# TensorE products split into 128 by 64 tiles, and one shared row instead of two, in a spectral convolution block

## The diff under test

The mixture, the pixels, the spectrum and the convolution's pairs are each written as two products with 64 output partitions instead of one with 128. The mixture now contracts over all 128 partitions, with a weight matrix that has zeros in the half of the other row. `SHARED_ROW` goes from 6 to 7, so in a shared strip TensorE takes three rows of the lower four where it took two, and VectorE one row where it took two. The second readings for the statistics of the later images stand in strips 3 to 13 instead of 3 to 21.

```diff
--- before.py
+++ after.py
@@ -43,7 +43,7 @@
 
 
 EARLY_STATS = (X_RING + 2, X_RING + 10)
-SLOTS_STATS = {0: (19, 20, 21), 1: (22, 23), 2: (24, 25), 3: (26,), 5: (27,), 9: (28,), 13: (29,), 17: (30,), 21: (31,)}
+SLOTS_STATS = {0: (19, 20, 21), 1: (22, 23), 2: (24, 25), 3: (26,), 4: (27,), 5: (28,), 6: (29,), 9: (30,), 13: (31,)}
 FIRST_SIGNS = (SIGN_LEAD + 1) // 2
 WEIGHT_LOADS = 8
 
@@ -55,7 +55,7 @@
 
 FOURTH_TAP = 5
 
-SHARED_ROW = 6
+SHARED_ROW = 7
 SHARED_STRIPS = N - CONV_LEAD - 3
 SHARED_TAPS = (1, 4, 7)
 A_TAPS = tuple(3 * dy + dx for dx in range(PE_COLUMNS, 3) for dy in range(3))
@@ -202,7 +202,8 @@
         blocks = sb("blocks", [128, QUAD])
         w_band_sb = sb("w_band_sb", [128, 12])
         diagonals = sb("diagonals", [128, 12, QUAD])
-        w_in_sb = sb("w_in_sb", [128, 2 * HID])
+
+        w_in_sb = sb("w_in_sb", [128, 2, 2 * HID])
         w_dw_sb = sb("w_dw_sb", [128, 2, TAPS])
         w_out_sb = sb("w_out_sb", [128, C])
         w_conv = sb("w_conv", [128, CONV_COLUMNS], BF16)
@@ -421,7 +422,7 @@
                 load(g)
             sp.dma_start(average, square[:, 1, :]).then_inc(average_in, 16)
             sp.dma_start(w0_sb, w0).then_inc(conv_weights, 16)
-            for dst, src in ((pick_sb, pick), (fft_sb, fft), (w_out_sb[:, :], w_out), (w_in_sb[:, :], w_in),
+            for dst, src in ((pick_sb, pick), (fft_sb, fft), (w_out_sb[:, :], w_out), (w_in_sb[:, :, :], w_in.rearrange("c (p h) -> c p h", p=2)),
                              (w_dw_sb[:, :, :], w_dw.rearrange("(c p) t -> p c t", p=HID)), (w_band_sb[:, :], w_band),
                              (ident, square[:, 0, :]), (sq[:, 2:4, :], square[:, 2:4, :])):
                 sp.dma_start(dst, src).then_inc(weights_in, 16)
@@ -843,8 +844,10 @@
                     pe.wait_ge(signed, min(m // 2 + 1 + m % 2, STRIPS // 2 * (m // STRIPS + 1)))
                 row = 1 + PAIRS * s
                 for dx in range(3):
-                    nc.tensor.matmul(bank, w_conv[:, 128 * dx:128 * dx + 128], signs[:, row:row + PAIRS, dx:dx + W],
-                                     start=(dx == 0), stop=False)
+                    for half in range(2):
+                        at = 128 * dx + 64 * half
+                        nc.tensor.matmul(bank[64 * half:64 * half + 64], w_conv[:, at:at + 64],
+                                         signs[:, row:row + PAIRS, dx:dx + W], start=(dx == 0), stop=False)
 
             def conv_beside(bank, m):
 
@@ -870,8 +873,9 @@
             def spectrum(use):
                 side_bank(use)
                 for r in range(PAIRS):
-                    last = nc.tensor.matmul(side[:, 128 * r:128 * r + 128], turned[:, r, :], to_spectrum,
-                                            start=True, stop=True)
+                    for half in range(2):
+                        last = nc.tensor.matmul(side[64 * half:64 * half + 64, 128 * r:128 * r + 128],
+                                                turned[:, r, 64 * half:64 * half + 64], to_spectrum, start=True, stop=True)
                 last.then_inc(side_full, 1)
 
             def mix(n, q):
@@ -888,8 +892,11 @@
                     pe.wait_ge(copied, u - 2 * FIRST_FRAMES)
                 for i in range(2):
                     for p in range(2):
-                        last = nc.tensor.matmul(mixed_h[:, p, i, :], spectra[64 * p:64 * p + 64, n % 2, 2 * q + i, :],
-                                                w_in_sb[64 * p:64 * p + 64, :], start=True, stop=True)
+
+                        for half in range(2):
+                            last = nc.tensor.matmul(mixed_h[64 * half:64 * half + 64, p, i, :],
+                                                    spectra[:, n % 2, 2 * q + i, 64 * half:64 * half + 64],
+                                                    w_in_sb[:, p, :], start=True, stop=True)
                 last.then_inc(mixed, 1)
 
             def pixels(n, q, c, bank=None):
@@ -911,8 +918,11 @@
 
                     pe.wait_ge(kept, 4 * n + 2 * q + c - (1 if n == LAST and q + c else 0))
                 for r in range(4):
-                    last = nc.tensor.matmul(bank[:, r, :], filtered[:, u % UNITS, 2 * (r % 2) + r // 2, HID * c:HID * c + HID],
-                                            to_pixels, start=True, stop=True)
+                    for half in range(2):
+                        at = HID * c + 64 * half
+                        last = nc.tensor.matmul(bank[64 * half:64 * half + 64, r, :],
+                                                filtered[:, u % UNITS, 2 * (r % 2) + r // 2, at:at + 64],
+                                                to_pixels, start=True, stop=True)
                 last.then_inc(fresh_full, 1)
 
             def pe_taps(n, q, rows, columns):
@@ -1258,9 +1268,10 @@
                          beside.transpose(0, 2, 1, 3, 4).reshape(2 * C, 6 * C)], 1)
 
     taps = a["L1_conv_w_dw"].reshape(2 * HID, 3, 3)[:HID].reshape(4, QUAD, 3, 3)
+    w_in = a["L1_conv_w_in"].T
     repeated = {
         "w0": w0,
-        "w_in": np.concatenate([a["L1_conv_w_in"].T] * 2, 0),
+        "w_in": np.block([[w_in, np.zeros_like(w_in)], [np.zeros_like(w_in), w_in]]),
         "w_dw": a["L1_conv_w_dw"].reshape(2 * HID, TAPS),
         "w_band": np.concatenate([taps.transpose(2, 1, 3, 0).reshape(TAPS // 3 * QUAD, 12),
                                   np.concatenate([taps[:, :, FOURTH_TAP // 3, FOURTH_TAP % 3].T] * 3, 1)], 0),
```

## The computation

```python
def _L0_conv_ref(x, weight):           # 3x3, 64 -> 64 channels, on signs
    bx, bw = _ste_binarize(x), _ste_binarize(weight)
    return conv_general_dilated(bx, bw, (1, 1), ((1, 1), (1, 1)))

def _L1_conv_ref(x, w_in, w_dw, fft_params, w_out):
    h = einsum('oc,bchw->bohw', w_in, x)                 # 64 -> 256 channels
    hf = rfft2(h in patches of 8 x 8) * fft_params
    h = irfft2(hf)
    h = depthwise_conv3x3(h, w_dw)                       # 256 channels
    x1, x2 = split(h, 2, axis=1)
    return einsum('oc,bchw->bohw', w_out, gelu(x1) * x2) # 128 -> 64

x = x + _L0_conv_ref(_gn(x), L0_conv_weight)             # x: (32, 64, 128, 128) f32
x = x + _L1_conv_ref(_gn(x), w_in, w_dw, fft_params, w_out)
```

## Baseline

| | |
|---|---|
| time, median of 3 | 898.84 us |
| the profiled execution's own time | 898.23 us |
| its span, slowest core (all cores) | 896.4 us (892.0 to 896.4) |
| TensorE, matmuls busy | 859.1 us, 96%, 6831 instructions |
| TensorE, weight loads busy | 525.3 us, 59% |
| VectorE busy | 819.2 us, 91% |
| ScalarE busy | 695.5 us, 78% |
| GpSimd busy | 720.3 us, 80% |
| chain that ended last | DVE 49%, PE 36%, SPq 6%, issue 5%, DMA 3% |

### One profiled run, no edit

The page is one execution under the profiler, slowest core; times in us unless marked ns, Lnnn a source line. Parts: engine busy times, 40 slices in busy tenths (PEclk is TensorE's granted clock), DMA queues, the critical chain, the costliest instruction groups (busy, mean ns, idle before and its releaser), DMA issues.

```text
span 896.4 us, 18702 instructions; the slowest of 8 cores (892.0 to 896.4 us)
## 1 busy us (share of the span) xinstructions
PE 859.1 (96%) x6831; PEld 525.3 (59%) x6831; DVE 819.2 (91%) x812; ACT 695.5 (78%) x1027; POOL 720.3 (80%) x376
## 2 busy tenths in 40 slices
PE   0989999999999999999999999999999999999996
PEld 0347665665666666566656665666566665666641
DVE  0564999998999999999999999999999999999998
ACT  4867887876878888887878788777787787788762
POOL 0000699997999999999999999999898988888875
PEclk9999999999999999999999999999999999999998
DMA  9999879899899989989898999878788888888865
GB/s 190 228 212 194 208 175 205 205 206 221 190 217 210 222 195 215 215 202 208 202 220 188 205 212 205 211 179 186 175 200 189 200 199 193 207 197 205 195 150 120
DMA packets 134494, 178.23 MB, mean 199 GB/s; under 512 B 19508, under 2 KB 102020, under 8 KB 134404
## 3 DMA queue, kind: packets, MB, share of 16 engines
q1 hardware_dynamic: 134116, 176.91, 88.8%
q10 hardware_dynamic: 288, 0.13, 0.1%
HBM read 26.06 MB, written 16.78 MB: 48 GB/s over the span
## 4 chain that ended last, share of the span: by engine, by line
DVE 49%; PE 36%; SPq 6%; issue 5%; DMA 3%; ACT 1%; ACTq 0%; DVEq 0%
DVE sums L1137 34%; PE sums L929 9%; PE fresh L914 8%; PE mixed_h L891 6%; DVE second L1137 5%; DVE gate L1137 5%; SPq L385 3%; DVE moments L1095 3%; PE side L873 2%; PE mixed_h L914 2%; PE side L961 2%; DMA band<-plane 2%; DVE mixed_h L1137 2%; PE sums L846 1%; SPq L418 1%
## 5 line engine op out<-in xcount | busy, mean ns | idle before, releaser
L1137 DVE SCALAR_TENSOR_TENSOR sums<-plane,w_dw_sb,sums 128x1024 f32<-128x1024 f32 (+1 forms) x558 | 593.4, 1104 | 10.7 <-PE sums L929 2.9
L496 POOL TENSOR_TENSOR filtered<-copied_h,gains 128x1024 f32<-128x1024 f32 x121 | 284.4, 2373 | 33.6 <-ACT copied_h L639 28.7
L929 PE MATMUL sums<-band,diagonals 128*32 128x512 f32 (+2 forms) x2064 | 218.9, 564 | 3.8 <-DMA band<-plane 3.5
L914 PE MATMUL fresh<-sq,filtered 128*128 128x128 f32 x1216 | 174.1, 286 | 0.0
L914 PEld LDWEIGHTS fresh<-sq,filtered 128*128 128x128 f32 x1216 | 147.2, 191 | 45.1 <-issue 44.2
L512 POOL TENSOR_TENSOR gate<-second,gate 128x1024 f32<-128x1024 f32 x63 | 149.2, 2368 | 8.6
L639 ACT COPY copied_h<-mixed_h 128x1024 f32<-128x1024 f32 x121 | 121.5, 1004 | 44.6 <-PE mixed_h L891 44.6
L503 POOL TENSOR_TENSOR second<-product,second 128x1024 f32<-128x1024 f32 x63 | 150.2, 2384 | 3.6 <-DVE second L1137 3.6
L891 PE MATMUL mixed_h<-w_in_sb,spectra 64*128 64x256 f32 x1024 | 145.2, 402 | 0.9 <-DVE filtered L1110 0.9
L891 PEld LDWEIGHTS mixed_h<-w_in_sb,spectra 64*128 64x128 f32 x1024 | 88.2, 186 | 87.1 <-issue 79.3
L929 PEld LDWEIGHTS sums<-band,diagonals 128*32 128x32 f32 (+1 forms) x2064 | 61.8, 109 | 130.4 <-issue 125.0
(11 more groups left out here) (105 smaller groups left out, 881.7 us busy)
## 6 DMA issues: line engine op xcount, KB each, us to landing
band<-plane SPq DMA_DIRECT2D x756, 130.0 KB, 3.0
band<-plane SPq DMA_DIRECT2D x240, 129.8 KB, 2.9
X<-in_x SPq DMA_DIRECT2D x64, 256.0 KB, 6.0
result<-X SPq DMA_DIRECT2D x56, 256.0 KB, 3.9
stat_x<-in_x SPq DMA_DIRECT2D x16, 256.0 KB, 6.4
band<-in_x SPq DMA_DIRECT2D x16, 256.0 KB, 7.2
result<-X SPq DMA_DIRECT2D x14, 128.0 KB, 2.5
X<-plane SPq DMA_DIRECT2D x12, 130.0 KB, 2.4
```

Of the source, the lines that this page charges most:

```text
L496: nc.gpsimd.tensor_tensor(filtered[:, u % UNITS, :, :], copied_h[:, u % 2, :, :], gains[:, :].unsqueeze(1).broadcast_to([128, 4, 2 * HID]) ...
L914: last = nc.tensor.matmul(bank[:, r, :], filtered[:, u % UNITS, 2 * (r % 2) + r // 2, HID * c:HID * c + HID], to_pixels, start=True, stop= ...
L929: last = nc.tensor.matmul(rows[QUAD * g:QUAD * g + QUAD, 0:there], diagonals[0:deep, 4 * dx + g, :], copies[0:deep, g, 4 * q:4 * q + there ...
L1137: nc.vector.scalar_tensor_tensor(out=goes, in0=window(n, c, tap, row, rows), scalar=w_dw_sb[:, c, tap:tap + 1], in1=there, op0=ALU.mult, o ...
```

## Timing with the edit

New time over old: 1.0737, so slower.

The changed kernel took 965.73 us (median of 4 runs) against 898.86 us for the kernel before on the same chip: a ratio of 1.0737, 95% interval 1.0711 to 1.0764. That is 66.9 us more, where 953 us had been forecast.

A forecast was written before the change was run, and what follows sets the result against it. TensorE and VectorE were both taken as full, with TensorE then setting the pace alone. A net +1.0 us in 42 strips and +0.8 us in 18 later ones, 56 us, led to 953 us, range 915 to 1000.

The forecast's parts named there:

- TensorE had no room: TensorE, busy 100.00 of 100 us from 300 to 400 us, was said to pay for any work it gains.
- The mixture was priced: TensorE's mixture: eight pairs of 256 columns one after the other, 0.8 to 1.0 us more, twice a strip.
- changes of tile shape: On TensorE, some six changes a strip were to be saved, at an estimated 0.1 us each.
- The hidden waits: Short waits on TensorE, hidden by its modelled ends, were to absorb part of the added work; no size given.
- the net of the whole change: Added time per strip: +1.0 us in 42 strips and +0.8 us in 18 later ones, 56 us.
- The shared row: On TensorE, the row moved from VectorE adds two slots of 128 columns, 0.25 us.
- VectorE's gift: Three VectorE operations halve in 42 strips: 0.40 us a strip, 17 us in all, lost in waits.
- The way to the other side: Dearer shape changes, gapless half-width tiles outweighing the mixture, and VectorE's 0.40 us a strip give 882 us; faster 0.11.

## Looking back

### Why the prediction was right, and by how much its terms were off

The prediction was slower, 953 us in a range of 915 to 1000 us, because TensorE had no room; the kernel took 965.7 us, 7.4% more than before.

**The main cause is the mixture.** Before, two products over 64 rows each ran side by side in the row halves of the array. After, each is a product over 128 rows of which half meet zeros, and what runs side by side is the two output halves of one product. Both halves stream the same 256 columns, so eight pairs pass one after the other where four did. The two mixtures of a strip went from 2.13 to 3.51 us. With the old mixture put back, and everything else of the change kept, the kernel took 902.6 us instead of 965.7; with the new mixture put alone into the old kernel it took 985.9 us. Two figures show that the columns count and not the instructions. In the changed kernel a pair of 128 columns took 1.75 / 16 = 0.11 us in the pixels and a pair of 256 columns 0.22 us in the mixture. With the products left undivided, at the old number of instructions, a mixture call took 1.92 us, more than in halves. The Trainium skill, TensorEngine Tiling (Array Packing), section Performance Considerations, advises two-fold row tiling where the contraction is at most 64 deep, as it is here; the trace agrees: eight instructions of 256 columns took 1.07 us in 64-row pairs and 1.92 us when all 128 rows were filled and the outputs undivided, a factor of 1.8.

**The mixture was priced too high.** The prediction added 0.8 to 1.0 us for each of a strip's two mixtures. They cost 0.71 and 0.67 us more, 1.38 us together and not 1.6 to 2.0. The price came from the projection, whose pair of 512 columns had 0.52 us of busy time; busy time counts the tail of a group, which overlaps the next: the projection is busy for 1.03 us, and the next group starts 0.85 us after it. From start to start a pair of 256 columns took 1.73 / 8 to 1.78 / 8 = 0.22 us.

**Too much was given back for changes of tile shape.** The prediction took back some six of them a strip, at an estimated 0.1 us each. The price is right at the projection, which takes 0.85 us when the next group has its shape and 0.96 us when it does not. A pixels call in halves takes 0.88 us after a mixture of its own shape and 0.93 us after the old one, so there the price is 0.05 us; the old pixels call in whole products, 0.99 us behind a mixture, took 1.78 / 2 = 0.89 us in the group of two behind the spectrum. In all 0.37 us a strip came back, not 0.6 us, and that includes small gains inside groups. The turn and the taps kept shapes of their own, and the turn, whose neighbour in front now has another shape, even lost 0.05 us. The Trainium skill, TensorEngine Tiling (Array Packing), section Tiling Modes, says that a change of tiling mode drains TensorE; these 0.05 to 0.11 us agree with it.

**The hidden waits were not there.** The prediction let short waits on TensorE, hidden in the profile, absorb a part of the added work. With the new mixture alone a strip grew by 1.47 us, of which the two mixtures make 0.81 and 0.76 us and the projection takes back 0.10 us; every other group kept its length to 0.01 us, so none of them held a wait that could shrink. The waits that the profile does show on TensorE are few: 3.5 us in all for the copies into `band` from 150 to 860 us of the kernel before. So the net of the whole change was +1.22 us in 42 strips and +0.98 us in the late ones, which have neither convolution nor shared row, where +1.0 and +0.8 had been put, and the forecast fell 13 us short. Of these, 2 us are a slip: the prediction's own 56 us on 898.8 us make 955 us, and it says 953.

**That the number came so near is in part luck.** The mixture, 0.2 to 0.6 us too dear, was set off by 0.2 us too much for the tile shapes and by the waits that did not exist. The direction and the engine that sets the pace were not luck: they rest on TensorE having been full, and the runs bear that out.

**The shared row and VectorE's gift came as forecast.** The prediction put the row at 0.25 us on TensorE and said that VectorE's gain would be lost in waits. The taps grew from 3.15 to 3.36 us; with the row given back to VectorE the changed kernel took 957.6 us, a ratio to the kernel before of 1.0646 instead of 1.0737. VectorE's three operations on the shared rows took 0.13 us less each, as forecast, and it waited 1.6 us a strip for the projection.

**The way to the other side did not open.** The prediction's rival was that equal tile shapes would outweigh the mixture. They do give something back, but with the old mixture in place the cut products and the shared row together make a strip of 12.91 us against 12.86 us before: the shared row's 0.21 us uses it up.

What stays open: in the late strips the kernel with the old mixture put back had a strip of 11.81 us where it did not wait, 0.2 us under the kernel before, and yet it came out 0.36% above. On its slowest core TensorE waited 9.9 us from 150 to 860 us for the copies of plane rows into `band`, where the kernel before waited 3.5 us; over all eight cores it is 4.6 to 9.9 us against 0.7 to 4.4 us, and the two cores that waited longest (8.7 and 9.9 us) are the two slowest. That these waits ate the gain was not tried by itself.

### What to carry to other kernels

Count the columns that must pass one after the other before reshaping products: a short contraction that already stands in pairs of rows loses its factor when zeros fill the other half, and halving the outputs of a 128-wide product adds instructions but takes no columns away; here it paid only where it gave neighbouring groups one tile shape. Price a group from its start to the next group's start, not by busy time or mean duration. And where two engines are both full, moving work from one to the other pays only if the receiving one has shrunk first: here the row moved to the fuller TensorE cost 8 us.

### What the runs showed of the hardware that was not expected

The kernel with the mixture's products left undivided was slower than the one with half-width products, 996.8 against 965.7 us, although it streams the same columns with half as many weight loads. The rows lay this to the tile shapes of the neighbours and not to the cut. A mixture call over all 128 rows took, from its start to the next group's:

| the call | group in front of it | group behind it | us |
|---|---|---|---|
| halves (16 instructions) | same shape | same shape | 1.73 |
| halves | another | same | 1.78 |
| halves | same | another | 1.82 |
| halves | another | another | 1.88 |
| undivided (8 instructions) | same | another | 1.82 |
| undivided | another | another | 1.92 |

The first two rows are the changed kernel, the next two the kernel before with the new mixture alone, the last two the changed kernel with the mixture undivided. Between equal neighbours the halves gain 0.00 to 0.04 us; by these rows most of what makes the undivided call longer in that kernel is that the groups around it have another shape. For products of 128 columns the difference is as small: sixteen took 1.78 us whole and 1.75 us halved. The rest of the 31 us is the change of shape at the groups beside the mixture: the projection takes 0.96 us against 0.85, the pixels calls 0.92 and 1.03 us against 0.88 and 0.98. No run changed the shapes alone; this is read from the same groups in different surroundings.
